# One turn of an eight-head cross attention: V held in two 64-column tiles while the transposed probabilities move, row sums by GpSimd additions and a product with ones

## The diff under test

The two heads of a pair now go to two 64-column tiles of TensorE (output partitions 0 to 63 and 64 to 127): a 128 x 64 block of V2 stands still, and 256 columns of PT2 move. The output comes out already transposed, so the eight transposes and ScalarE's copy of O2T are gone. The column of ones is gone; GpSimd adds the six key blocks of PT2 (128 x 768 with 128 x 768, then 128 x 256 twice), and a product with a block of ones sums over the partitions and spreads the sum over the 64 rows of the head. VectorE takes the reciprocal of 128 x 256 sums in place of 128 x 4. PT2 has four buffers in place of two, the products with V are spread over the steps of n, and the order of VectorE's and GpSimd's work is changed; GpSimd's filling of V2 with ones before the loop is left out.

```diff
--- before.py
+++ after.py
@@ -1536,14 +1536,16 @@
         QHH = sb("l2_QHH", [P, 2, H2, SQ], F16, at=l2)
         QLM = sb("l2_QLM", [P, 2, H2, SQ], F16, at=l2)
         HALF = [slice(0, HD2), slice(HD2, P)]
-        V2 = sb("l2_V", [P, 2, KB2, H2, HD2 + 1], at=l2)
+        V2 = sb("l2_V", [P, 2, KB2, H2, HD2], at=l2)
         ka = sb("l2_ka", [P, 2, SK], at=l2)
         kb = sb("l2_kb", [P, 2, SK], at=l2)
         nm2 = sb("l2_nm", [P, QT, H2], at=l2)
         nm2T = sb("l2_nmT", [H2, SQ], F16, at=l2)
-        PT2 = sb("l2_PT", [P, 2, KB2, SQ], at=l2)
-        rs2 = sb("l2_rs", [P, 2, QT], at=l2)
-        O2 = sb("l2_O", [P, QT, H2, HD2], at=l2)
+        NP2 = 4
+        PT2 = sb("l2_PT", [P, NP2, KB2, SQ], at=l2)
+        half2 = sb("l2_half", [P, KB2 // 2, SQ], at=l2)
+        PS2 = sb("l2_PS", [P, NP2, SQ], at=l2)
+        rs2 = sb("l2_rs", [P, SQ], at=l2)
         O2T = sb("l2_oT", [P, NC2, SQ], at=l2)
         ONES = int(np.ones(2, np.float16).view(np.int32)[0])
         H2_COPIES = 2 + H2
@@ -1561,33 +1563,51 @@
                 pool.wait_ge(S["l2_ve2"], turn)
                 rsqrt(pool, rstd[:, 6:8], ve[:, 6:8]).then_inc(S["l2_rstd2"], 1)
 
-            def copy_keys(turn, u):
-
-                pool.wait_ge(S["l2_rstd2"], turn + 1)
+            def copy_keys(turn, u, chunks):
+
                 def heads(r, k, at, first):
                     pool.tensor_copy(KH1[HALF[r], u, k, at], KHL[HALF[r], u, k, at]).then_inc(S["l2_h"], 1)
                     if r == 1:
                         pool.wait_ge(S["l2_h"], H2_COPIES * (turn - 1) + first + 2)
 
-                pool.wait_ge(S["l2_Kl"], turn)
-                pool.nop(nofuse=True)
-                for r in range(2):
-                    heads(r, slice(r, H2, 2), slice(SK, NK2), 0)
-                for c in range(NC2):
+                if chunks[0] == 0:
+                    pool.wait_ge(S["l2_Kl"], turn)
+                    pool.nop(nofuse=True)
+                    for r in range(2):
+                        heads(r, slice(r, H2, 2), slice(SK, NK2), 0)
+                for c in chunks:
                     pool.wait_ge(S["l2_K"], NC2 * (turn - 1) + c + 1)
                     pool.nop(nofuse=True)
                     for r in range(2):
                         heads(r, 2 * c + r, slice(0, SK), 2 + 2 * c)
 
+            COPY_AFTER = {1: 0, 2: 1, 3: 2, 4: 3}
+
+            def sums(own, b, h):
+
+                pool.wait_ge(S["l2_P"], b * NU2 + (h + 1) * (KB2 // 2))
+                own.step(pool, pool.tensor_tensor(half2[:], PT2[:, h % NP2, 0:3, :], PT2[:, h % NP2, 3:6, :], ALU.add))
+                own.step(pool, pool.tensor_tensor(half2[:, 0, :], half2[:, 0, :], half2[:, 1, :], ALU.add))
+                if h >= NP2:
+                    pool.wait_ge(S["l2_AV"], b * NC2 + h // 2 - 1)
+                pool.tensor_tensor(PS2[:, h % NP2, :], half2[:, 0, :], half2[:, 2, :], ALU.add).then_inc(S["l2_PS"], 1)
+                pool.wait_ge(S["l2_PS"], b * H2 + h + 1)
+
             norms(1)
-            pool.memset(V2[:], 1.0).then_inc(S["l2_init"], 1)
             norms(2)
-            copy_keys(1, 0)
+            pool.wait_ge(S["l2_rstd2"], 2)
+            copy_keys(1, 0, range(NC2))
+            own = Tally(S["l2_pool"], 2 * 2 * H2)
             with pool.Fori(0, B // 2) as i:
+                own.at(i)
                 for u in range(2):
                     b = 2 * i + u
+                    for h in range(H2):
+                        sums(own, b, h)
+                        if h in COPY_AFTER:
+                            copy_keys(b + 2, 1 - u, [COPY_AFTER[h]])
                     norms(b + 3)
-                    copy_keys(b + 2, 1 - u)
+                own.end()
 
         def l2_sync(sp):
             with sp.Fori(0, B // 2) as i:
@@ -1659,12 +1679,10 @@
 
             def divide(b, c):
 
-                dve.wait_ge(S["l2_AV"], b * H2 + 2 * c + 2)
-                o = bk(2 + c % 2)[:, 0:2 * QT * (HD2 + 1)].rearrange("p (r j d) -> p r j d", j=QT, d=HD2 + 1)
-                dve.reciprocal(rs2[:], o[:, :, :, HD2]).then_inc(S["l2_rs"], 1)
+                dve.wait_ge(S["l2_AV"], b * NC2 + c + 1)
+                dve.reciprocal(rs2[:], bk(2 + c % 2)[:, SQ:]).then_inc(S["l2_rs"], 1)
                 dve.wait_ge(S["l2_rs"], b * NC2 + c + 1)
-                dve.tensor_tensor(O2[:, :, 2 * c:2 * c + 2, :].rearrange("p j r d -> p r j d"), o[:, :, :, 0:HD2],
-                                  rs2[:].unsqueeze(3).broadcast_to([P, 2, QT, HD2]), ALU.mult).then_inc(S["l2_O"], 1)
+                dve.tensor_tensor(O2T[:, c, :], bk(2 + c % 2)[:, 0:SQ], rs2[:], ALU.mult).then_inc(S["l2_O"], 1)
 
             before = L0_OWN + (F0_OWN + L1_OWN) * (B // 2) + E1_OWN * (B // G1)
             own = Tally(S["dve"], 2 * NORMS2 + ROT2, before)
@@ -1674,7 +1692,7 @@
 
             dve.memset(QLM[:].bitcast(I32), 0)
             dve.memset(KH1[:].bitcast(I32), ONES).then_inc(S["l2_init"], 1)
-            dve.wait_ge(S["l2_init"], 2)
+            dve.wait_ge(S["l2_init"], 1)
             queries_latents(1, 0)
             rotate(own, 1, 0, range(NC2))
             moments(own, 1)
@@ -1688,18 +1706,17 @@
                     b = 2 * i + u
                     moments(own, (b + 2) % B)
                     queries_latents(b + 2, 1 - u)
-                    rotate(own, b + 2, 1 - u, range(0, 3))
+                    rotate(own, b + 2, 1 - u, range(NC2))
                     divide(b, 0)
-                    rotate(own, b + 2, 1 - u, range(3, NC2))
+                    maxima(b + 2, range(0, 4))
+                    divide(b, 1)
+                    maxima(b + 2, range(4, 9))
+                    divide(b, 2)
+                    maxima(b + 2, range(9, 14))
+                    divide(b, 3)
                     dve.wait_ge(S["l2_lt"], b + 2)
                     norms(own, (b + 2) % B, b + 3)
-                    maxima(b + 2, range(0, 2))
-                    divide(b, 1)
-                    maxima(b + 2, range(2, 8))
-                    divide(b, 2)
-                    maxima(b + 2, range(8, 11))
-                    divide(b, 3)
-                    maxima(b + 2, range(11, 15))
+                    maxima(b + 2, range(14, 15))
                     dve.wait_ge(S["y"], 2 * B + b + 1)
                     x = X[:, bass.ds(QT * b, QT), :]
                     dve.tensor_tensor(x, bk(2)[:, 0:SQ].rearrange("p (t d) -> p t d", d=D), x, ALU.add).then_inc(S["x"], 1)
@@ -1741,7 +1758,7 @@
             tokens(1)
             latents(1, 0)
             latent_keys(1, 0)
-            act.wait_ge(S["l2_init"], 2)
+            act.wait_ge(S["l2_init"], 1)
             values(1, 0, range(KB2))
             with act.Fori(0, B // 2) as i:
                 for u in range(2):
@@ -1752,17 +1769,15 @@
                     latents(b + 2, 1 - u)
                     latent_keys(b + 2, 1 - u)
                     for h in range(H2):
-                        if h >= 2:
-                            act.wait_ge(S["l2_AV"], b * H2 + h - 1)
+                        if h >= NP2 and h % 2 == 0:
+                            act.wait_ge(S["l2_AV"], b * NC2 + h // 2 - 1)
                         for k in range(KB2 // 2):
                             n = h * (KB2 // 2) + k
                             act.wait_ge(S["l2_ST"], b * NU2 + n + 1)
-                            act.activation(PT2[:, h % 2, 2 * k:2 * k + 2, :], bk(n % 2).rearrange("p (k q) -> p k q", q=SQ),
+                            act.activation(PT2[:, h % NP2, 2 * k:2 * k + 2, :], bk(n % 2).rearrange("p (k q) -> p k q", q=SQ),
                                            ACT.Exp).then_inc(S["l2_P"], 1)
                             if n in V_AFTER:
                                 values(b + 2, 1 - u, V_AFTER[n])
-                    act.wait_ge(S["l2_ot"], b + 1)
-                    act.activation(O2T[:], bk(2, 2).rearrange("p a (c q) -> p (a c) q", q=SQ), ACT.Copy).then_inc(S["l2_oT"], 1)
 
 
         V_BANK = [6, 7, 4, 5, 6, 7]
@@ -1841,36 +1856,34 @@
                 for u in range(2):
                     b = 2 * i + u
 
-                    def scores_t(h):
-
-                        for k in range(KB2 // 2):
-                            n = h * (KB2 // 2) + k
-                            if n >= 2:
-                                pe.wait_ge(S["l2_P"], b * NU2 + n - 1)
-                            for a in range(2):
-                                t = 2 * k + a
-                                at, to = slice(t * P, (t + 1) * P), bk(n % 2)[:, a * SQ:(a + 1) * SQ]
-                                pe.matmul(to, KHL[:, u, h, at], QHH[:, u, h, :], start=True, stop=False)
-                                ins = pe.matmul(to, KH1[:, u, h, at], QLM[:, u, h, :], start=False, stop=True)
-                            ins.then_inc(S["l2_ST"], 1)
-                            if n in K_AFTER:
-                                keys(b + 2, K_AFTER[n])
-                            if n in V_AFTER:
-                                values(b + 2, V_AFTER[n])
```

(72 more changed lines are left out.)

## The program it belongs to

```python
xn = layer_norm(ctx_1024, gamma_x, beta_x)            # 8 x 512 x 128
ln = layer_norm(layer_norm(x), gamma_l, beta_l)       # 8 x 256 x 128
q = (ln @ Wq).reshape(b, m, 8, 64) * 64 ** -0.5
k_x, v_x = split(xn @ Wkv); k_l, v_l = split(ln @ Wkv)
k_x = rope_rotate_k(k_x)
k = concatenate([k_x, k_l], axis=tokens)              # 768 keys
v = concatenate([v_x, v_l], axis=tokens)
sim = einsum('bhid,bhjd->bhij', q, k)
attn = softmax(sim, axis=-1)
out = einsum('bhij,bhjd->bhid', attn, v).reshape(b, m, 512)
x = x + out @ Wo
```

## Where the time went without the edit

| | |
|---|---|
| median of 3 runs | 1727.67 us (1726.09 to 1729.57) |
| the profiled execution's span | 1725.5 us |
| busy in the span | TensorE 1320.5 us, VectorE 1351.4, ScalarE 724.8, GpSimd 379.3 |
| one turn, from its first exponential to the next turn's | 1103.62 to 1164.56 us, 60.94 us |
| the last product with V of that turn ends | 1150.83 us |
| granted TensorE clock in the eight turns | 0.97 to 1.00 of full speed |

### Its profile

The page is one execution under the profiler, slowest core; times in us unless marked ns, Lnnn a source line. Parts: engine busy times, 40 slices in busy tenths (PEclk is TensorE's granted clock), DMA queues, the critical chain, the costliest instruction groups (busy, mean ns, idle before and its releaser), DMA issues.

```text
span 1725.5 us, 25547 instructions
## 1 busy us (share of the span) xinstructions
PE 1320.5 (77%) x8189; PEld 835.3 (48%) x8193; DVE 1351.4 (78%) x2728; ACT 724.8 (42%) x1167; POOL 379.3 (22%) x372
## 2 busy tenths in 40 slices
PE   2578888786436269999999469999989999976670
PEld 1244454443225233433433226777667677654560
DVE  6988888887878769999999697768757867854547
ACT  1155666564223245555555204343333433423440
POOL 3600000000012104444444222021021011201530
PEclk9989999998556669999999669999999999988895
DMA  6000000000000000000000000000000000000200
GB/s 185 1 1 1 2 1 0 0 0 0 0 0 0 9 10 18 22 19 18 23 18 14 1 0 1 2 1 0 0 1 1 1 0 0 0 1 0 74 24 24
DMA packets 24526, 20.42 MB, mean 12 GB/s; under 512 B 3053, under 2 KB 20762, under 8 KB 24474
## 3 DMA queue, kind: packets, MB, share of 16 engines
q1 hardware_dynamic: 24474, 19.74, 3.9%
HBM read 18.65 MB, written 1.05 MB: 11 GB/s over the span
## 4 chain that ended last, share of the span: by engine, by line
PE 37%; issue 28%; DVE 20%; POOL 9%; ACT 5%; POOLq 0%; DVEq 0%; SPq 0%; DMA 0%; ACTq 0%
PE psum L1872 10%; POOL e_al L1385 8%; DVE l_QA L520 3%; PE psum L1817 2%; PE psum L1853 2%; PE psum L1854 2%; PE psum L1806 2%; PE psum L1830 2%; PE psum L1807 2%; POOL rstd L377 2%; PE psum L827 1%; DVE st L362 1%; PE psum L2012 1%; PE psum L1789 1%; DVE l_nm L1657 1%
## 5 line engine op out<-in xcount | busy, mean ns | idle before, releaser
L377 POOL TENSOR_TENSOR rstd<-ve,mhalf 128x2 f32<-128x2 f32 (+3 forms) x58 | 55.6, 958 | 1056.0 <-DVE ve L368 1056.0
L520 DVE TENSOR_REDUCE l_QA<-psum 128x1 f16<-128x512 f32 x288 | 191.1, 688 | 35.9 <-PE psum L753 35.7
L1385 POOL TENSOR_TENSOR e_al<-e_a,e_ah 128x512 f16<-128x512 f32 x129 | 149.3, 1157 | 206.6 <-ACT e_ah L1462 206.6
L1760 ACT ACTIVATE l_PT<-psum 128x512 f32<-128x512 f32 x192 | 111.9, 596 | 188.1 <-PE psum L1854 187.0
L1872 PEld LDWEIGHTS psum<-l_V,l_PT 128*128 128x128 f32 x1536 | 176.6, 192 | 7.8 <-issue 3.8
L1872 PE MATMUL psum<-l_V,l_PT 128*128 128x65 f32 x1536 | 177.8, 274 | 0.0
L636 ACT ACTIVATE l_PT<-psum 128x1024 f32<-128x1024 f32 x128 | 131.6, 1028 | 91.7 <-PE psum L811 91.0
L753 PE MATMUL psum<-l_KT,l_QT 128*128 128x512 f16 x288 | 113.8, 397 | 57.8 <-DVE l_QA L520 50.0
L1657 DVE TENSOR_REDUCE l_nm<-psum 128x1 f32<-128x768 f32 x144 | 130.2, 950 | 26.1 <-PE psum L1831 23.8
L1512 DVE SCALAR_TENSOR_TENSOR e_a<-e_fg,e_u 128x512 f32<-128x512 f32 x128 | 120.3, 940 | 4.4
L1462 ACT ACTIVATE e_ah<-e_a 128x512 f16<-128x512 f32 x129 | 81.2, 630 | 78.1 <-DVE e_a L1512 78.1
(11 more groups left out here) (404 smaller groups left out, 2828.8 us busy)
## 6 DMA issues: line engine op xcount, KB each, us to landing
e_wn<-in_L_ffn_w SPq DMA_DIRECT2D x33, 128.0 KB, 2.0
l_m<-in_mask_Bx1xSxS_if SPq DMA_DIRECT2D x8, 512.0 KB, 3.5
e_wn<-in_L_ffn_w SPq DMA_DIRECT2D x33, 64.0 KB, 1.8
padb<-in_mask_BxS_ik SPq DMA_DIRECT2D x1, 1024.0 KB
out<-X SPq DMA_DIRECT2D x2, 512.0 KB, 3.2
X<-in_x SPq DMA_DIRECT2D x1, 896.0 KB, 11.3
Wkv<-in_L_xattn_Wkv SPq DMA_DIRECT2D x1, 512.0 KB
CT<-in_ctx SPq DMA_DIRECT2D x1, 256.0 KB, 2.7
```

What stands on the lines that cost most here:

```text
L520: dve.tensor_reduce(QA[:, u, n % QT, n // QT, NEGMAX:NEGMAX + 1], bk(4 + n % 2), AX.X, ALU.max, negate=True).then_inc(S["l0_max"], 1)
L1385: pool.tensor_tensor(e1_al[:, a, :], e1_a[:, a, :], e1_ah[:, a, :], ALU.subtract).then_inc(S["e1_al"], 1)
L1760: act.activation(PT2[:, h % 2, 2 * k:2 * k + 2, :], bk(n % 2).rearrange("p (k q) -> p k q", q=SQ), ACT.Exp).then_inc(S["l2_P"], 1)
```

## A guess before measuring

VectorE was to replace TensorE as the bound: 43.7 + 6.3 + 3 = 53 us busy plus 7 waiting, 60 a turn against 60.9. Eight turns save 7 us, the omitted V2 filling one or two: 1719 us, range 1692 to 1752.

## Measured

Change in run time: +4.1%.

The kernel takes 1800.24 us (median of 4 runs, 1794.87 to 1801.24) against 1726.88 us for the kernel before in the same comparison: a ratio of 1.0413, 95% interval 1.0386 to 1.0439, or 73 us more. The profiled execution took 1800.32 us, with a span of 1798.5 us.

A forecast was written before the change was run, and what follows sets the result against it.

The forecast's parts named there:

- The additions would cost VectorE 3 us a turn: In the key rotations, GpSimd's additions lengthen 12 two-SBUF-input VectorE operations by a quarter microsecond each: 3 us a turn.
- the way to slower: In the rotations each addition blocks VectorE for its whole length: 8 us a turn, 1759 us, or 1739 if half hidden.
- Four reciprocals of 128x256 cost 6.3 us a turn more: VectorE's four reciprocals take 1.75 us each in place of 0.18 for 128x4, adding 6.3 us a turn.
- VectorE is busy for 53 us and waits for 7, so a turn takes 60: VectorE's 43.7 + 6.3 + 3 us, plus 7 waiting at the turn's end and start, give 60 in place of 60.9.
- TensorE saves 9 us a turn: The product with V, 22.2 us a turn, becomes cheaper and eight transposes (1.1 us) go; most wasn't expected to arrive.
- the 14 of the sum: TensorE's 24 pairs of 64-column products with V and 4 products with ones take 14 us a turn.
- 0.5 us a step: Each pair of 64-column products with V on TensorE takes 0.5 us, from an earlier stage's 0.52 us for four tiles.
- TensorE's clock stays: TensorE's granted clock, 1.00 in the profiled stretch before the change, was expected to stay.

## Afterwards

### Why the change made the kernel slower, and which steps of the prediction failed

**The main cause: GpSimd's additions hold VectorE back in the key rotations.** The changed kernel took 1800.2 us against 1726.9, 73 us more. With GpSimd's additions cut to 8 of 256 columns it took 1746.4 us, so they cost 54 us. Where VectorE's reciprocals were cut to 4 of 256 columns as well, they cost 43 us (1763.3 against 1720.2). (The kernel before took 1730.1 us beside these runs and 1726.9 beside the changed kernel, so a difference between the two sets is good to some 3 us.) Put into the kernel before, on data that nobody writes and with a result that nobody reads, additions of the same sizes made it 39 us slower (1769.0 against 1730.1), though only three of eight a turn met VectorE's work up to the end of the rotations. The second cause is the reciprocals of 128x256: with them alone cut the kernel took 1763.3 us, 37 us less. In the timeline of the changed kernel (start us, length us) both engines' rows lie like this:

```profile
1188.59 1.83 POOL L1589 TENSOR_TENSOR l_half<-l_PT 128x768 f32<-128x768 f32 x1 [2.89 <-ACT l_PT L1777]
1190.49 1.06 POOL L1590 TENSOR_TENSOR l_half<-l_half 128x256 f32<-128x256 f32 x1
```

```profile
1188.06 0.68 DVE L1668 TENSOR_TENSOR l_KHL<-l_ka,l_KHL 64x512 f16<-64x512 f32 x1
1188.76 2.20 DVE L1668 TENSOR_TENSOR l_KHL<-l_ka,l_KHL 64x512 f16<-64x512 f32 x1
...
1190.99 0.69 DVE L1660 TENSOR_TENSOR l_ka<-psum,cosT 128x512 f32<-128x512 f32 x1
```

The addition starts at 1188.59, when the first of two subtractions is about to end, and is over at 1190.42. The second subtraction takes 2.20 us in place of 0.69 and ends at 1190.96, 0.54 us behind the addition. That is less than one takes undisturbed, so it can't have done much before the addition was through. The Trainium skill, SBUF — State Buffer, section "Who interferes with whom", states that rule: a VectorE instruction with two SBUF inputs, or a copy or cast in a two-port mode, and a GpSimd instruction that reads SBUF exclude each other for a whole instruction. The traces agree: the subtractions with two SBUF inputs went from 686 to 1129 ns on average, casts from 422 to 815, and the operation with an input in PSUM stayed at 689 to 692. GpSimd is held back too: its next addition, begun beside that subtraction, took 1.06 us in place of 0.72. The mode in which the casts and copies ran stands in no trace.

**How it reaches the end.** TensorE's values and the next batch's scores wait for the rotated keys. Waits of TensorE's products for values on VectorE's rotations, over the whole span (us in total, times, longest), of the kernel before, after, with the additions cut, and of the kernel before with the additions put in:

```profile
PE psum L1817 <- DVE l_kb L1641: 2.0, 2, 1.2
```

```profile
PE psum L1832 <- DVE l_kb L1661: 38.2, 15, 4.3
```

```profile
PE psum L1834 <- DVE l_kb L1663: 12.4, 13, 2.4
```

```profile
PE psum L1844 <- DVE l_kb L1668: 26.2, 14, 2.4
```

TensorE never waited for the sums themselves: the profile of the changed kernel shows no wait of its products with ones that GpSimd ended.

A turn of each kernel, from the start of the query work to the end of the rotations, from there to the end of the last row maximum, and to the next start (differences of rows of VectorE's timeline, in us, the mean of the seven turns that lie whole in the loop):

| kernel | rotations end | last maximum | next start | turn |
|---|---|---|---|---|
| before | 23.8 | 32.6 | 5.4 | 61.8 |
| after | 31.9 | 34.4 | 4.7 | 71.0 |
| additions cut | 26.4 | 34.1 | 4.4 | 64.9 |
| reciprocals cut | 32.6 | 29.4 | 5.0 | 67.0 |
| both cut | 25.7 | 30.5 | 5.3 | 61.5 |
| before, additions added | 28.6 | 32.9 | 5.2 | 66.6 |

Of the 9.2 us a turn that were lost, 8.1 stand in the first column. With the additions cut 5.5 of them go, and 7.0 where the reciprocals are cut too. The 2 to 3 us that stay are put down to GpSimd's key copies, which now lie beside the rotations, and to what is left of the additions; no run took the copies away. The reciprocals' price stands in the second column: 34.4 us with them, 29.4 without.

Point by point:

- *The additions would cost VectorE 3 us a turn.* This is the step that failed. It was a quarter of a microsecond, taken from an earlier stage, for each of 12 operations with two SBUF inputs. Measured: VectorE's work up to the end of the rotations became 8.4 us a turn longer, some 5.5 to 7 us by the additions and the rest beside the key copies. In the earlier stage's disturbed row the GpSimd operation had only 0.49 us left when VectorE's began; in the rotations, GpSimd was busy for 19 of 25 us and VectorE had hardly anything else to do but such operations. Casts and copies, which have one SBUF input, weren't counted at all and make 4.3 of the 8.4. The prediction named whole-instruction blocking as the way to slower, at 8 us a turn and 1759 us. That mechanism came true and was given too small a chance. Its 8 us agree with the 8.4 partly by luck, as it counted ten additions and copies of 1 us where GpSimd was busy for 19 us, and its 1759 us were still 41 too few, for the reason in the third point.
- *Four reciprocals of 128x256 cost 6.3 us a turn more.* The size of one was right: 1.74 to 1.76 us. Of the 50 us in eight turns, 37 reached the end with the additions in place, 26 without them; the rest ran while VectorE would have waited: its waits a turn were 11.5 us in the changed kernel, 12.9 with the reciprocals cut and 14.4 with both cuts.
- *VectorE is busy for 53 us and waits for 7, so a turn takes 60.* A turn took 71.0 us, and three terms of this sum were short. The additions and copies are 5.4 us of the missing 11 (8.4 in place of 3). The 43.7 us that it started from belong to a stretch of 59 us; a whole turn of the kernel before had 45.2, 1.5 us more. And VectorE waited for 11.5 us a turn, not 7. In the shortest of the turns its waits were 9.5 us: 3.7 for the queries, 2.5 for the products with ones, 2.6 for scores and 0.8 for GpSimd's norms. VectorE became the busiest engine, as the sum said, but was not busy throughout: it and TensorE waited for each other in turns.
- *TensorE saves 9 us a turn.* The saving was smaller, and hardly on the path. With additions and reciprocals cut, the product with V took 15.0 us a turn and the products with ones 2.5, 17.5 in place of the 14 of the sum; against 22.2 and the eight transposes' 1.1 before, the saving is 5.8 us. Of that the kernel got 10 us in eight turns (1720.2 us against 1730.1). About half of the 24 steps of scores lie beside the rotations, and there nothing was gained: with both cuts TensorE was busy for 21.7 of 25.4 us, before for 21.5 of 23.7. Behind the rotations, from their end to the last division, the stretch fell from 25.6 to 23.9 us. There a step of the product between two half-precision steps takes about 0.67 us with the gap ahead of it, not 0.5. Doing six in a row (0.44 us each) gained nothing, 1723.5 against 1720.2 us: VectorE's waits for TensorE stayed, 9.9 us a turn in place of 9.2. I had called 0.5 us a step and named no place where it would be gained.
- *TensorE's clock stays.* It did not quite: around the turn's start it was granted 0.77 to 0.80 after VectorE had kept TensorE waiting, against 1.00 before; these are means of stretches in which the clock was at 1.2 GHz for a part and at 2.4 GHz for the rest. With both cuts it was 0.76 there too and the kernel was faster than before, so this isn't the main cause. But over a whole turn the mean was 0.90 to 0.95 after the change and 0.97 with both cuts, so a part of what the additions and reciprocals cost may have come by way of the clock. Its price alone wasn't measured.

The parts don't add: 54 and 37 us for the two cuts, 80 for both together. Once one is cut, a part of the other's work runs behind waits.

### What to carry to other kernels

Before work is given to an idle GpSimd, list what VectorE does in the same microseconds. In these traces one GpSimd addition of 1.8 us held back a pair of subtractions with two SBUF inputs by 1.5 us and a pair of copies by 1.2 us, and smaller additions a pair of casts by 0.8 us (1.70 in place of 0.86), while operations with one input in PSUM kept their time. Then ask whether that VectorE stretch gates TensorE. A saving on the busiest engine counts only in the stretch where the others wait for that engine. Cut the disputed parts one by one and together, since the pair shows how much gain was there to be had.

### What the runs showed of the hardware that I had not expected

- VectorE's casts from f32 to f16 in SBUF (64x512, 422 ns undisturbed) take 815 ns on average beside GpSimd's additions and copies, although they have a single SBUF input.
- GpSimd's own key copies, one input and f16, disturb the rotations as well: with both cuts the rotations still ended 25.4 us after the start of the query work (23.7 before, with no copy beside them), and a pair of casts took 1.97 us beside a copy in place of 0.86.
- Two 64-column products of 256 f32 columns take 0.44 us together when such steps follow each other, about what one such product takes at full width (four in 1.9 us), and 0.58 us to the next start when half-precision products stand before and behind them.
